# Transposed activations leave PSUM through VectorE instead of ScalarE, in an attention and mixture-of-experts layer on eight cores

## Chip, cores and metric

One Trainium2 chip, all 8 NeuronCores, one launch. The metric is the device time of the slowest core in microseconds (us). The cores run the same program on different rows of the input and don't talk to each other.

## What is computed

`x` is 4 x 4096 x 2048 in float32. Every core gets 2048 of the 16384 tokens (half a sequence).

```python
x = x + layernorm(attn(layernorm(x)))
x = x + layernorm(ffn(layernorm(x)))

# attn: q, k, v = x wq^T, x wk^T, x wv^T; rope on q, k; 16 heads, 4 kv heads, dh 128
#       linear attention with a decaying 128 x 128 state per head, chunk after chunk:
scores = einsum('bhid,bhjd->bhij', qi, ki) * diag
o      = einsum('bhij,bhje->bhie', scores, vi) + einsum('bhid,bhde->bhie', qi * q_dec, kv)
kv     = blk * kv + einsum('bhjd,bhje->bhde', ki * k_dec, vi)
#       output times wo^T
# ffn:  softmax router over 8 experts, top 2; h = silu(x W1^T) * (x W3^T); y = h W2^T,
#       weighted and summed, plus one shared expert
```

## The kernel before

Everything runs in groups of 512 tokens (`GRP`), four tiles of 128 tokens (`TPG`).

**Stage A, 0 to about 1260 us.** Eight groups. The first four (`is_pre`, "pre groups") work only on k, v and the state, for the tokens that stand ahead of this core's own. The last four ("main groups") also compute q, scores and output. A group goes: K projection with rope (`rope_dve`: three VectorE instructions, L479, L481, L484, and one or two on GpSimd, L487, L493), V projection (moved out by VectorE at L570), transposes of k (L580, moved out by ScalarE at L587 into `k_tok_s`), in main groups the Q projection with rope, then `ln_late()`, then four chunks of attention. In a chunk, GpSimd scales k (`kt_s`, L669), the state is decayed (L679 on VectorE, L682 on GpSimd), TensorE multiplies (L688) and VectorE adds (L697); main groups first compute scores (L622), mask them on VectorE (L632, `st_s`), and make the output (L642, L648, moved out by ScalarE at L658).

The layer norm of the next group is spread over the present one: `ln_early` loads a tile (ScalarE's DMA queue, L264), takes its statistics on VectorE (L362, L367), finishes them on ScalarE (L372, L377) and VectorE (L382), and normalises on ScalarE into bfloat16 (L389). `ln_late` calls `transpose_tile` for each of the four tiles.

**Stage A2, about 1260 to 1800 us.** Output projection (`a2_outproj`), then `a2_tile`: layer norm, residual, second layer norm, `transpose_tile` for four tiles into `xn2T_s`, router logits (L279 with `gwT_s`, moved out at L808) and the gate chain (L316 to L353), and the store of `xn2T_s` to HBM (SyncE's DMA queue, L258). The projection of group g+1 is emitted ahead of `a2_tile(g)`.

**Stage B, from about 1800 us.** The experts: two passes over 1024 tokens, TensorE busy throughout. `transpose_tile` isn't used here.

**`transpose_tile`** turns one tile (128 tokens x 2048) in two halves. A half is eight 128 x 128 transposes on TensorE (L401) into `psT`, which is 128 x 1024 bfloat16, one whole PSUM bank, and one instruction (L407) that moves the bank to SBUF. There is one `psT`, shared with the transposes of k, so the next half can't begin before L407 has read the bank:

```python
R.emit("tensor", go, reads=[b_src, b_ident], writes=[bpsT], inc=s_pe)
act(lambda s_, _h=half: s_.activation(..., psT[:]..., AF.Copy), [bpsT], [b_dstT])
```

**What sets the order.** Nothing schedules. `R.emit` appends each instruction to its engine's list, in the order of the Python code, with the semaphore waits that the buffers' last writer and readers ask for. Engines work through their lists strictly in that order. `act`, `vec`, `pool` append to ScalarE, VectorE, GpSimd; `sync_dma`, `act_dma`, `wt_dma` append a DMA to the lists of SyncE, ScalarE, GpSimd.

`transpose_tile` is called 48 times (32 tiles in stage A, the first four of them ahead of everything, and 16 in stage A2), so L407 runs 96 times.

Of the kernel before, what the change touches and what calls it, by code (L numbers as in the profile page):

```python
# [10 lines left out]
AF = mybir.ActivationFunctionType  # L11
# [134 lines left out]
def build_program(cfg: Cfg):  # L146
# [43 lines left out]
    with ExitStack() as OUT:  # L190
# [14 lines left out]
        psT = e(nc.psum_tensor("psT", [128, 1024], BF16))  # L205
# [77 lines left out]
        def vec(fn, reads=(), writes=()):  # L283
            R.emit("vector", fn, reads=list(reads), writes=list(writes), inc=s_dv)

        def act(fn, reads=(), writes=()):
            R.emit("scalar", fn, reads=list(reads), writes=list(writes), inc=s_ac)
# [106 lines left out]
        def transpose_tile(src_ap, b_src, dstT, b_dstT, tt, ntiles):  # L394
            dv = dstT[:].rearrange("p (k t) -> p k t", k=16)
            for half in range(2):
                def go(t_, _h=half):
                    inst = None
                    for kk in range(8):
                        k = _h * 8 + kk  # L400
                        inst = t_.transpose(psT[:, kk * 128:(kk + 1) * 128],  # L401
                                            src_ap[:, k * 128:(k + 1) * 128],
                                            ident_s[:])
                    return inst
                R.emit("tensor", go, reads=[b_src, b_ident], writes=[bpsT],
                       inc=s_pe)
                act(lambda s_, _h=half: s_.activation(  # L407
                    dv[:, _h * 8:(_h + 1) * 8, tt * 128:(tt + 1) * 128],
                    psT[:].rearrange("p (k t) -> p k t", k=8), AF.Copy),
                    [bpsT], [b_dstT])  # L410

        vec(lambda v: v.memset(eps_s[:], EPS), [], [b_eps])
# [8 lines left out]
        with ExitStack() as PA:  # L421
# [78 lines left out]
            def ln_steps(ga2):  # L500
                is_pre2 = ga2 < cfg.n_pre
                g2 = ga2 if is_pre2 else ga2 - cfg.n_pre
                src_x2 = xpre_in if is_pre2 else x_in
                def a1_load(tt):
                    xts, bx = x_t[tt % 3], b_xt[tt % 3]
                    row0 = g2 * GRP + tt * 128
                    act_dma(d_x0 if tt % 2 == 0 else d_x1, xts[:],
                            src_x2.ap()[row0:row0 + 128, :], writes=[bx])
                def a1_apply(tt):
                    xts, bx = x_t[tt % 3], b_xt[tt % 3]  # L510
                    ln_apply(xn1_t[tt % 4][:], xts[:], bx, b_xn1[tt % 4],
                             tt % 4)
                def st(tt):
                    ln_stats_staged([(x_t[tt % 3][:], b_xt[tt % 3], tt % 4)])
                early = [
                    lambda: (a1_load(0), a1_load(1), st(0)),
                    lambda: (st(1), a1_apply(0), a1_load(2)),
                    lambda: (st(2), a1_apply(1), a1_load(3)),
                    lambda: (st(3), a1_apply(2)),
                    lambda: (a1_apply(3),),  # L520
                ]
                def late():
                    for tt in range(TPG):
                        transpose_tile(xn1_t[tt % 4][:], b_xn1[tt % 4],
                                       xn1T_s, b_xn1T, tt, TPG)
                return early, late
# [213 lines left out]
        with ExitStack() as PA2:  # L740
# [34 lines left out]
            def a2_tile(g):  # L775
# [21 lines left out]
                for tt in range(TPG):  # L797
                    xts, bx = x2_t[tt % 4], b_x2[tt % 4]
                    ln_apply(xn2_t[tt % 2][:], xts[:], bx, b_xn2[tt % 2], tt % 4)
                    transpose_tile(xn2_t[tt % 2][:], b_xn2[tt % 2], xn2T_s,  # L800
                                   b_xn2T_t[tt], tt, TPG)
# [259 lines left out]
```

How the kernel before makes its waits and increments, by code:

```python
            @getattr(self.block, name)  # L136
            def _(en, _batch=batch):
                for waits, fn, inc, n in _batch:
                    for s_, v_ in waits:
                        en.wait_ge(s_.h, v_)
                    inst = fn(en)
                    if inc is not None:
                        inst.then_inc(inc.h, n)
# [87 lines left out]
            @block.sync  # L231
            def _(sy):
                for s_ in dma_sems:
                    if s_.v:
                        sy.wait_ge(s_.h, s_.v)
                sy.nop().then_inc(s_bar.h, 1)
                sy.wait_ge(s_bar.h, tgt)
            @block.gpsimd
            def _(g):
                g.wait_ge(s_po.h, s_po.v)
                g.nop().then_inc(s_bar.h, 1)
                g.wait_ge(s_bar.h, tgt)
# [1 line left out]
                @getattr(block, name)  # L244
                def _(en, _es=es):
                    en.wait_ge(_es.h, _es.v)
                    en.nop().then_inc(s_bar.h, 1)
                    en.wait_ge(s_bar.h, tgt)
# [749 lines left out]
            @block.sync  # L998
            def _(sy):
                sy.wait_ge(s_out.h, s_out.v)
```

## Time and profile before

| | |
|---|---|
| timed runs | 5535.51 and 5665.43 us, median 5600.47 |
| profiled execution, slowest core | 4952.99 us |
| its span (first to last instruction) | 4951.4 us |
| spans of the eight cores | 4915.5 to 4951.4 us |
| mean granted TensorE clock | 0.889 to 0.896 of full speed |

The profile page is of the slowest core. All times below are us from the start of its span. PE is TensorE's matmul row, PEld its weight loads, DVE is VectorE, ACT ScalarE, POOL GpSimd, SP SyncE; ACTq and SPq are the DMA issues from those engines' queues. "L407" is line 407 of the kernel. In a timeline a row gives start, duration, engine, line, operation, output and inputs, count, and in brackets how long the engine had been idle and what ended that.

### The profile page before, as it was taken

To read this page: it belongs to the slowest core of one execution; us is meant where nothing else is said; L and a number is where in the kernel's file an instruction comes from. 1 tells how busy PE (TensorE), PEld (TensorE's weight loads), DVE (VectorE), ACT (ScalarE), POOL (GpSimd) and SP (SyncE) were. 2 spreads that over 40 slices of the span, in tenths; PEclk is the share of its full clock that TensorE was granted. 3 is DMA by queue.
4 is the path that set the end of the run, shared out by engine and by line. 5 is a ranking of instruction groups with operands and counts; after the bars stand their busy time and mean duration, and the time that the engine had idled before them with its cause. 6 is when DMAs were issued, how large, how long until landed. Compare 5 with 4: busy or idle time off the path is not lost.

```text
span 4951.4 us, 52323 instructions; the slowest of 8 cores (4915.5 to 4951.4 us)
## 1 busy us (share of the span) xinstructions
PE 3940.0 (80%) x19328; PEld 1868.3 (38%) x19328; DVE 1378.8 (28%) x2132; ACT 642.8 (13%) x882; POOL 781.0 (16%) x633
## 2 busy tenths in 40 slices
PE   3433367667844439999999999999899999999992
PEld 1222243334322214444444444444344444444441
DVE  3333354445133320022112211222302212221235
ACT  2111121221122221100000000000020000000000
POOL 1222243244000001111111111101011111111100
PEclk8666678788866669999999999999899999999996
DMA  5444413221444357766786668667866776677663
GB/s 119 106 106 105 101 71 124 90 73 52 187 153 153 152 116 81 78 69 77 77 85 67 75 72 85 70 92 86 169 69 77 84 79 69 77 81 82 69 94 127
DMA packets 725796, 470.07 MB, mean 95 GB/s; under 512 B 593200, under 2 KB 701744, under 8 KB 704048
## 3 DMA queue, kind: packets, MB, share of 16 engines
q0 software_dynamic: 690512, 244.38, 45.6%
q1 hardware_dynamic: 25824, 155.23, 8.5%
q10 hardware_dynamic: 9216, 67.11, 4.0%
q8 instruction: 164, 2.69, 0.2%
q14 instruction: 80, 0.66, 0.0%
HBM read 643.94 MB, written 67.11 MB: 144 GB/s over the span
## 4 chain that ended last, share of the span: by engine, by line
PE 74%; DMA 8%; DVE 7%; issue 5%; ACT 3%; POOL 2%; DVEq 0%; ACTq 0%; POOLq 0%; SPq 0%
PE ps L279 70%; DMA wq_buf<-wqT 2%; DVE mv_s L362 2%; PE psT L401 2%; DVE M_s L697 1%; DMA out<-x2b_t 1%; DMA wo_buf<-scr_wo 1%; ACT xn1T_s L407 1%; POOL kt_s L669 1%; DVE st_s L632 1%; ACT xn_t L389 1%; DMA x_t<-x 1%; POOL M_s L682 1%; DMA x_t<-xpre 1%; DMA xn2T_h<-scr_xn2T 1%
## 5 line engine op out<-in xcount | busy, mean ns | idle before, releaser
L279 PE MATMUL ps<-xn2T_h,w_buf 128*128 128x512 bf16 x9216 | 2004.6, 381 | 65.0 <-DMA xn2T_h<-scr_xn2T 37.2
L279 PEld LDWEIGHTS ps<-xn2T_h,w_buf 128*128 128x128 bf16 x9216 | 904.3, 98 | 1162.3 <-issue 83.1
L279 PE MATMUL ps<-w_buf,h_s 128*128 128x512 bf16 x4608 | 997.5, 379 | 10.2 <-DVE h_s L893 10.1
L893 DVE TENSOR_TENSOR h_s<-silu_t,ps 128x512 bf16<-128x512 f32 x288 | 198.2, 688 | 1911.8 <-PE ps L279 1857.4
L279 PEld LDWEIGHTS ps<-w_buf,h_s 128*128 128x128 bf16 x4608 | 449.8, 98 | 556.5 <-issue 17.7
L935 DVE SCALAR_TENSOR_TENSOR y_s<-ps,dw_s,y_s 128x512 f32<-128x512 f32 x480 | 360.4, 751 | 479.9 <-PE ps L279 479.9
L270 POOL DMA_DIRECT2D w_buf<-w1T x142 | 162.3, 1143 | 1957.1 <-PE ps L279 1231.5
L401 PE MATMUL psT<-ident_s,xn_t 128*128 128x128 bf16 x768 | 93.5, 298 | 402.4 <-ACT xn_t L389 213.2
L889 ACT ACTIVATE silu_t<-ps 128x512 f32<-128x512 f32 x288 | 172.0, 597 | 1686.5 <-PE ps L279 1611.9
L279 PE MATMUL ps<-wo_buf,o_g 128*128 128x512 bf16 x1024 | 226.9, 385 | 61.2 <-DMA wo_buf<-scr_wo 61.2
L279 PE MATMUL ps<-xn1T_s,wq_buf 128*128 128x512 bf16 x1024 | 228.1, 386 | 6.8 <-DVE rtmp L484 6.8
L401 PEld LDWEIGHTS psT<-ident_s,xn_t 128*128 128x128 bf16 x768 | 71.7, 134 | 424.5 <-issue 423.8
L270 POOL DMA_DIRECT2D w_buf<-w2T x70 | 61.3, 876 | 944.6 <-PE ps L279 754.1
L270 POOL DMA_DIRECT2D w_buf<-w3T x142 | 162.5, 1144 | 300.0 <-PE ps L279 261.4
L279 PE MATMUL ps<-wvT_s,xn1T_s 128*128 128x512 bf16 x512 | 125.9, 409 | 90.4 <-DVE v_s L570 82.7
L279 PEld LDWEIGHTS ps<-wo_buf,o_g 128*128 128x128 bf16 x1024 | 101.3, 99 | 185.6 <-issue 68.5
L697 DVE TENSOR_TENSOR M_s<-M_s,ps 128x512 f32<-128x512 f32 x128 | 88.1, 688 | 239.7 <-PE ps L688 146.7
L279 PEld LDWEIGHTS ps<-xn1T_s,wq_buf 128*128 128x128 bf16 x1024 | 101.5, 99 | 131.9 <-issue 16.0
L362 DVE BATCH_NORM_STATS2 mv_s<-x_t 128x6 f32<-128x512 f32 x192 | 127.1, 689 | 74.1 <-DMA x_t<-xpre 41.5
L889 ACT ACT_TABLE_LOAD x18 | 23.1, 1283 | 929.4 <-PE ps L279 917.0
L688 PE MATMUL ps<-v_s,kt_s 128*128 128x128 bf16 x512 | 60.4, 290 | 104.5 <-POOL kt_s L669 96.2
L279 PE MATMUL ps<-xn1T_s,wkT_s 128*128 128x512 bf16 x512 | 122.5, 403 | 19.5 <-DVE rtmp L484 17.9
(79 smaller groups left out, 1879.0 us busy)
## 6 DMA issues: line engine op xcount, KB each, us to landing
w_buf<-w1T POOLq DMA_DIRECT2D x142, 512.0 KB, 7.9
w_buf<-w3T POOLq DMA_DIRECT2D x142, 512.0 KB, 8.2
w_buf<-w2T POOLq DMA_DIRECT2D x70, 1024.0 KB, 9.4
x_t<-x ACTq DMA_DIRECT2D x32, 1024.0 KB, 6.4
wq_buf<-scr_wq SPq DMA_DIRECT2D x32, 1024.0 KB, 4.9
wo_buf<-scr_wo SPq DMA_DIRECT2D x16, 2048.0 KB, 8.0
x_t<-xpre ACTq DMA_DIRECT2D x16, 1024.0 KB, 4.9
scr_x<-x_t SPq DMA_DIRECT2D x16, 1024.0 KB, 3.9
```

The source lines that it names most:

```text
L270: R.emit("gpsimd", lambda g_: g_.dma_start(out=dst_ap, in_=src_ap), reads=list(reads), writes=list(writes), inc=sem, inc_n=16, pre_waits=pw)
L279: inst = t_.matmul(_ap, l, r_, start=(i == 0), stop=(i == n - 1))
L362: vec(lambda v, _i=i, _s=src_ap, _o=o: v.bn_stats(mv_s[:, _o + _i * 6:_o + (_i + 1) * 6], _s[:, _i * 512:(_i + 1) * 512]), [b_src], [b_mv[ ...
L389: act(lambda s: s.activation(dst_ap, src_ap, AF.Identity, bias=mv_s[:, o + 2:o + 3], scale=mv_s[:, o + 1:o + 2]), [b_src, b_mv[slot]], [b_ ...
L401: inst = t_.transpose(psT[:, kk * 128:(kk + 1) * 128], src_ap[:, k * 128:(k + 1) * 128], ident_s[:])
L407: act(lambda s_, _h=half: s_.activation(dv[:, _h * 8:(_h + 1) * 8, tt * 128:(tt + 1) * 128], psT[:].rearrange("p (k t) -> p k t", k=8), AF ...
L632: vec(lambda v, _bk=bk: v.tensor_tensor(st_s[:, _bk * 512:(_bk + 1) * 512], ps[_bk][:, :], ddiag_s[:, _bk * 512:(_bk + 1) * 512], ALU.mult ...
L688: inst = t_.matmul(ps[_bk][:, hh * 128:(hh + 1) * 128], kt_s[:, h * 128:(h + 1) * 128], v_s[:, _c * 512 + (h // NKVG) * 128: _c * 512 + (h ...
L697: vec(lambda v, _h0=h0, _bk=bk: v.tensor_tensor(M_s[:, _h0 * 128:(_h0 + 4) * 128], M_s[:, _h0 * 128:(_h0 + 4) * 128], ps[_bk][:, :], ALU.a ...
L889: act(lambda s, _pp=pp, _l=tpl: s.activation(silu_t[:, 0:_l], ps[_pp][:, 0:_l], AF.Silu), [bps[pp]], [b_silu])
L893: v.tensor_tensor(h_s[:, _i * THF + _t0: _i * THF + _t0 + _l], silu_t[:, 0:_l], ps[_pp + 1][:, 0:_l], ALU.mult),
L935: v.scalar_tensor_tensor(_y, ps[_pp][:, :], dw_s[:, _t * 16 + _e: _t * 16 + _e + 1], _y, ALU.mult, ALU.add),
```

## The change

`transpose_tile` moves `psT` out with VectorE's `tensor_copy` instead of ScalarE's `activation` with `Copy`. Source, destination, types and dependencies are the same; nothing else in the kernel changes.

```diff
                 R.emit("tensor", go, reads=[b_src, b_ident], writes=[bpsT],
                        inc=s_pe)
-                act(lambda s_, _h=half: s_.activation(
+                vec(lambda v, _h=half: v.tensor_copy(
                     dv[:, _h * 8:(_h + 1) * 8, tt * 128:(tt + 1) * 128],
-                    psT[:].rearrange("p (k t) -> p k t", k=8), AF.Copy),
+                    psT[:].rearrange("p (k t) -> p k t", k=8)),
                     [bpsT], [b_dstT])
```

Where the instruction stands in VectorE's list, in a pre group (`mv_s` is the layer-norm statistics, `M_s` the attention state, `blkbc_s` its decay):

```order
 L367 BN_AGGR mv_s<-mv_s 128x2
 L382 SCALAR_TENSOR_TENSOR mv_s<-mv_s 128x1
+L407 COPY xn1T_s<-psT 128x8x128 x8
 L679 TENSOR_TENSOR M_s<-M_s,blkbc_s 128x512
 L697 TENSOR_TENSOR M_s<-M_s,ps 128x512 x2
```

The eight copies of the group stand between the last statistics instruction of tile 3 and the first decay of the state, in all four pre groups.

VectorE's list in a main group (`rtmp_1` is rope's intermediate, `st_s` the masked scores):

```order
 L481 TENSOR_TENSOR rtmp_1<-ps,sin_s 64x512
 L484 TENSOR_TENSOR rtmp_1<-ps,sin_s 64x512
+L407 COPY xn1T_s<-psT 128x8x128 x8
 L632 TENSOR_TENSOR st_s<-ps,ddiag_s 128x512 x4
 L679 TENSOR_TENSOR M_s<-M_s,blkbc_s 128x512
```

Here they stand behind the rope of the last head and ahead of the mask of the first chunk, in three of the four main groups (the last has no next group to transpose for).

ScalarE's list in stage A2, one group, before (`xn_t` is the normalised tile, `lg_s` the router logits):

```order
L377 ACTIVATE mv_s<-mv_s 128x1 x4
L389 ACTIVATE xn_t<-x_t,mv_s 128x2048
L407 ACTIVATE xn2T_s<-psT 128x8x128 x2
L389 ACTIVATE xn_t<-x_t,mv_s 128x2048
L407 ACTIVATE xn2T_s<-psT 128x8x128 x2
L389 ACTIVATE xn_t<-x_t,mv_s 128x2048
L407 ACTIVATE xn2T_s<-psT 128x8x128 x2
L389 ACTIVATE xn_t<-x_t,mv_s 128x2048
L407 ACTIVATE xn2T_s<-psT 128x8x128 x2
L320 ACTIVATE lg_s<-lg_s 128x8 x4
```

And the same stretch of ScalarE's list in the changed kernel:

```order
L377 ACTIVATE mv_s<-mv_s 128x1 x4
L389 ACTIVATE xn_t<-x_t,mv_s 128x2048 x4
L320 ACTIVATE lg_s<-lg_s 128x8 x4
L136 UNCONDITIONAL_BRANCH
L771 ACTIVATE attn_g<-ps 128x512 x16
```

The four normalisations now follow each other on ScalarE, without the moves between them; the eight moves of the group stand on VectorE, between L382 and L808. The number and order of TensorE's, GpSimd's and SyncE's instructions are the same as before.

## Rows read from the trace of the kernel before

**Rows 1.** What ended TensorE's idle time before transposes, whole span (us, times)

```profile
  ACT xn_t L389: 213.2, 17
...
  ACT xn1T_s L407: 161.3, 56
...
  ACT xn2T_s L407: 22.2, 16
```

**Rows 2.** Timeline of stage A2, first group

```profile
1413.88 1.01 PE L401 MATMUL psT<-ident_s,xn_t 128*128 128x128 bf16 x8 [36.41 <-ACT xn_t L389]
...
1416.26 1.01 PE L401 MATMUL psT<-ident_s,xn_t 128*128 128x128 bf16 x8 [1.38 <-ACT xn2T_s L407]
...
1418.35 2.08 ACT L389 ACTIVATE xn_t<-x_t,mv_s 128x2048 bf16<-128x2048 f32 x1
...
1420.68 1.01 PE L401 MATMUL psT<-ident_s,xn_t 128*128 128x128 bf16 x8 [3.40 <-ACT xn_t L389]
...
1436.70 1.01 PE L401 MATMUL psT<-ident_s,xn_t 128*128 128x128 bf16 x8 [1.37 <-ACT xn2T_s L407]
...
1437.86 1.02 ACT L407 ACTIVATE xn2T_s<-psT 128x1024 bf16<-128x1024 bf16 x1 [1.41 <-PE psT L401]
1438.22 0.17 DVE L808 COPY lg_s<-ps 128x8 f32<-128x8 f32 x1 [25.99 <-PE ps L279]
...
1438.96 0.32 SPq L258 DMA_DIRECT2D scr_xn2T<-xn2T_s  x1
...
1459.03 57.55 PE L279 MATMUL ps<-wo_buf,o_g 128*128 128x512 bf16 x256 [19.21 <-DMA wo_buf<-scr_wo]
```

**Rows 3.** Nearest VectorE instructions, 0 to 1800 us, by form

```profile
L570 DVE CAST v_s<-ps 128x512 bf16<-128x512 f32 x32 | 22.1, 692 | 71.6 <-PE ps L279 71.0
...
L808 DVE COPY lg_s<-ps 128x8 f32<-128x8 f32 x16 | 2.7, 167 | 106.2 <-PE ps L279 106.2
```

**Rows 4.** Timeline of a V projection: TensorE waits for VectorE's move

```profile
215.06 1.49 DVE L570 CAST v_s<-ps 128x512 bf16<-128x512 f32 x2
...
215.90 9.54 PE L279 MATMUL ps<-wvT_s,xn1T_s 128*128 128x512 bf16 x32 [17.02 <-DVE v_s L570]
```

**Rows 5.** Timeline of the first pre group's layer norm

```profile
122.49 4.06 ACT L389 ACTIVATE xn_t<-x_t,mv_s 128x2048 bf16<-128x2048 f32 x2
...
122.79 0.69 DVE L679 TENSOR_TENSOR M_s<-M_s,blkbc_s 128x512 f32<-128x512 f32 x1
126.46 1.00 ACT L407 ACTIVATE xn1T_s<-psT 128x1024 bf16<-128x1024 bf16 x1
...
127.71 1.01 PE L401 MATMUL psT<-ident_s,xn_t 128*128 128x128 bf16 x8 [16.69 <-ACT xn1T_s L407]
...
142.49 1.01 PE L401 MATMUL psT<-ident_s,xn_t 128*128 128x128 bf16 x8 [1.43 <-ACT xn1T_s L407]
...
144.03 0.69 DVE L697 TENSOR_TENSOR M_s<-M_s,ps 128x512 f32<-128x512 f32 x1 [20.55 <-PE ps L688]
```

**Rows 6.** Timeline of the start: the first V projection

```profile
83.59 16.04 PE L279 MATMUL ps<-wvT_s,xn1T_s 128*128 128x512 bf16 x64 [7.66 <-DMA wvT_s<-wvT]
```

**Rows 7.** Timeline of the first main group behind Q

```profile
681.10 0.68 DVE L484 TENSOR_TENSOR rtmp<-ps,sin_s 64x512 f32<-64x512 f32 x1
...
681.23 0.61 PE L401 MATMUL psT<-ident_s,xn_t 128*128 128x128 bf16 x8 [1.38 <-ACT xn1T_s L407]
...
685.29 1.01 PE L401 MATMUL psT<-ident_s,xn_t 128*128 128x128 bf16 x8 [1.43 <-ACT xn1T_s L407]
...
695.08 1.01 PE L401 MATMUL psT<-ident_s,xn_t 128*128 128x128 bf16 x8 [1.46 <-ACT xn1T_s L407]
...
696.62 0.69 DVE L632 TENSOR_TENSOR st_s<-ps,ddiag_s 128x512 bf16<-128x512 f32 x1 [14.84 <-PE ps L622]
```

**Rows 8.** State instructions on VectorE, whole span (ns min/median/max)

```profile
L679 DVE TENSOR_TENSOR M_s<-M_s,blkbc_s x64: 680/692/3146, 122.8 to 1243.6; 128x512 f32<-128x512 f32 x64
```

**Rows 9.** Eleven transpose stretches; this is the eighth (us, busy, PEclk, DMA)

```profile
1413.00:1439.00 26.00, 9.38 (x112) 7.70 (x112) 0.51 (x4) 14.86 (x12) 0.00 (x0) 0.50 0.00 0
```

## Prediction

> **What bounds the kernel now.** I read the page first: its slices show TensorE nearly always busy in stage B, which never calls `transpose_tile`, and well under half busy in stages A and A2, where all 96 moves out of `psT` stand. Then I asked what TensorE waits for at its transposes: 213.2 us for the normalised tile, 161.3 and 22.2 us for the move out of `psT` [rows 1]. These waits matter only where the transposes are themselves on the path to the end, so I went through the timeline at three kinds of place. With one `psT` a half tile is a closed loop: eight transposes, hand over, move, hand back. In a pre group it takes 2.44 us: the six periods from 127.71 to 142.49 [rows 5]. That is 1.01 of transposes, 1.02 of move, and 0.41 of the two hand-overs; 0.15 of these lie ahead of the move (1436.70 + 1.01 to 1437.86 [rows 2]), 0.26 behind it.
>
> **The price of the move on VectorE, d.** No row of before shows VectorE reading bfloat16 from PSUM, so d is bounded. By elements: 8 take 0.167 us and 512 take 0.692 [rows 3], so 1.04 ns each, and 1024 would take 1.22 us. By bytes: the 512 float32 of L570 are the same 2 KB per partition, one whole bank, as `psT`'s 1024 bfloat16, and take 0.69. I take 0.69, the nearest row in what is read, and keep 1.22 as the other end. The hand-back to TensorE I leave at 0.26. The V projection's first move ends at 215.06 + 0.69 = 215.75 and TensorE starts at 215.90 [rows 4], 0.15, so 0.26 is not too kind; 0.1 less in 92 loops would be 9 us more gain.
>
> The Trainium skill (VectorE: DVE Perf Modes, "The perf-mode tier table") says that a copy with an operand in PSUM still reaches up to two elements a cycle if its types are 16 bit; its cycle formula gives an estimate of 0.66 us for this copy, and 1.19 without that mode. By the first figure the sum below would be some 3 us larger, by the second it would be about 7 us. The same page says that ScalarE sits closer to PSUM, which speaks against the move; no run here shows either yet.
>
> **Stage A2, four groups.** ScalarE's list now has the normalisation of tile 1 (2.08 us, L389 at 1418.35) behind both moves of tile 0, and the next transposes wait for it until 1420.68 [rows 2]. So a tile takes 6.8 us where the loops need 4.9. In the changed kernel the four normalisations follow each other, one each 2.08 us, well ahead of TensorE's two loops a tile; `xn2_t` has two buffers, so the third only waits for the first tile's transposes. What remains is the loop of 1.01 + 0.41 + d: 2.11 us (2.64 at the other end). From the first to the eighth half it is 1436.70 - 1413.88 = 22.82 us now, and 7 x 2.11 = 14.8 (18.5) after. Gain 8.0 (4.3). The eighth move then ends 1.16 + d = 1.85 (2.38) after its transposes start, instead of 2.18 (1437.86 + 1.02). Two things follow. SyncE's store of `xn2T_s` (1438.96) waits for that move, and behind it in SyncE's list stand the loads of `wo_buf` for which TensorE sits idle 19.21 us until 1459.03 [rows 2]. In groups 0 and 1 this is the path: it moves by 8.0 + 0.3 = 8.3 (4.1). In groups 2 and 3 no projection follows, and the path goes through L808 and the gate chain. L808 starts 1.52 us after the eighth transposes do; on VectorE it now stands behind the eighth move, at 1.85 (2.38), so here the gain is 8.0 - 0.3 = 7.7 (3.4). Together 2 x 8.3 + 2 x 7.7 = 32.0 us (15.0).
>
> **Stage A, pre groups, four times.** ScalarE's first move stands behind the last two normalisations (4.06 us from 122.49), at 126.46, though its transposes ended long ago. VectorE is free when it now starts L679, at 122.79 [rows 5]. The first move is therefore at 122.79, and the second transposes at 122.79 + d + 0.26 = 123.74 instead of 127.71: 4.0 earlier (3.4). Six loops take 6 x 2.11 = 12.7 instead of 14.8: 2.1 more (at the other end 15.8, 1.1 less). Against this L679, hidden under the transposes until now, stands behind the eight moves: the state's first addition (L697) starts 1.54 after the eighth transposes now, and will start 1.16 + d + 0.69 + 0.17 = 2.71 (3.24) after them; costs 1.2 (1.7). The 0.69 is L679; the 0.17, for the hand-over between two dependent instructions, is an estimate from the length of the smallest copy [rows 3]. Net 4.9 (0.6) a group, 19.6 (2.4) in four. The chain behind it (state, weight casts on GpSimd's queue, rope) starts from that addition and moves as a whole.
>
> The very first transposes, ahead of group 0, gain 6 us by the same working, but the first V projection waits for the DMA of its weights until 83.59, 7.66 idle [rows 6], and that load waits only for the one ahead of it in GpSimd's queue. This gain is worth nothing.
>
> **Stage A, main groups, three times.** Here VectorE is the busy one. The rope of the last head ends at 681.10 + 0.68 = 681.78, and the first move waits for it, so the second transposes start at 681.78 + d + 0.26 = 682.73 instead of 681.23: 1.5 late (2.0). Behind that, the first loops are short because the transposes take 0.61, at the higher clock; from 685.29 on they take 1.01 [rows 7]. Now six loops take 13.85. After: two at 1.71 and four at 2.11, 11.9 (at the other end one at 2.24 and five at 2.64, 15.4). The eighth transposes start 0.5 earlier (3.6 later). The mask L632, now 1.54 behind them, needs the eighth move ahead of it on VectorE: 1.85 (2.38). So it starts about where it did: 0.2 earlier (4.5 later). In three groups nothing (13.5 lost). What queues behind the waiting moves on VectorE is only this mask and what depends on it; GpSimd's part of rope is already fed.
>
> **The sum.** 32.0 + 19.6 + 0 = 51.6 us, against 15.0 + 2.4 - 13.5 = 3.9 at the other end. On the profiled execution, 4952.99 us with a span of 4951.4, that gives 4901, 1.0% less. The two timed runs are 12 to 14% above the profiled one, with 130 us between them; I can't read from the trace why. The saved time is made of moves and hand-overs in places where TensorE is idle, so I take it as the same number of microseconds there: 5600.47 - 51.6 = 5549 us.
>
> **Rivals.**
> - *The move costs by elements, 1.22 us.* For it: every VectorE row of 512 elements takes about 0.69 whatever its types [rows 3]. Against it: all of those have a float32 operand. Gain 3.9, 5597 us.
> - *The clock rises.* In a transpose stretch of stage A2 TensorE is granted 0.50, the lower level of 1.2 GHz [rows 9]; transposes then take 1.01 instead of 0.61. A tighter loop is busier, and if it were granted the higher level of 2.4 GHz, 7 loops in each of four A2 groups and four pre groups would be 0.40 shorter: 22 us more, 5526 us. Against it: in main groups the clock fell after two loops of 2.03 us [rows 7], which is as tight as the new one.
> - *Slower: the moves are held beside GpSimd.* The longest L679 took 3.15 us against a median of 0.69 [rows 8]; it stood beside GpSimd's scaling of k (L669). In main groups that instruction runs during the transposes. A move held like L679 loses 2.46 us, three times 7.4. It decides only if d is also by elements: 3.9 - 7.4 is 3.5 us slower, 5604 us. Without it the change turns to a loss from d = 1.26 on, since 47.7 us of gain go over 0.53 us of d. Against it: L632, which reads PSUM, took its usual 0.69 [rows 7]. The Trainium skill (SBUF — State Buffer, on the shared port pair) says that a VectorE instruction blocks on GpSimd only with two SBUF inputs or in a mode with two ports, which a read of PSUM can't use; by that rule this rival is out and nothing else changes.
>
> **How the numbers follow.** Forecast 0.70, by elements 0.16, clock 0.08, slower 0.06. The costs alone span 5526 to 5604 (with quicker hand-backs some 9 us lower). The time is compared with a median of two runs 130 us apart, so as much as half of that, 65 us, goes on either side: 5450 to 5650. A measurement of this kernel can tell about 2% from no change, 112 us. No case reaches that in either direction; what I leave to faster (0.09) and slower (0.05) is the spread of the runs, more on the side of the gain.
>
> **What would show it.** In the changed profile: L407 on VectorE at 0.69 (or 1.22); loops of 2.1 us in the pre groups and A2; four L389 of A2 back to back; TensorE's wait at L401 for the normalised tile down by three gaps of about 2 us a group; the second transposes of main groups about 1.5 us late; the idle time before the `wo_buf` projection unchanged near 19 us, which says that the gain was passed on; stage B as long as before. The forecast is wrong if L407 takes over 1.2 us, if the A2 stretches don't shorten from 25 to about 17 us, or if stage B or the weight loads grow by what the first 1800 us lose.

## Result and the profile after

| | before | after |
|---|---|---|
| timed runs, median (lowest to highest) | 5380.85 us (4951.39 to 5665.43), 10 runs | 5283.59 us (4893.72 to 5603.52), 11 runs |
| ratio of the runs, 95% interval | | 0.9901 (0.9870 to 0.9931) |
| profiled execution, its span | 4952.99 us, 4951.4 us | 4916.87 us, 4915.3 us |
| spans of the eight cores | 4915.5 to 4951.4 us | 4873.4 to 4915.3 us |

The forecast ratio, 5549 / 5600.47, was 0.9908. The change makes the kernel 1.0% faster. That is less than the 2% that this measurement calls different, though the interval of the ratio lies wholly below 1. The median of 5283.59 us lies outside the range that I gave. The medians are high because many executions lose 200 to 700 us to a lower clock on one die or both, in either kernel; the ratio leaves those out.

First the waits of TensorE (profiled core; us in total, times, longest), in answer to [rows 1]:

```profile
PE psT L401 <- ACT xn_t L389: 170.2, 5, 44.7
PE psT L401 <- DVE xn1T_s L407: 129.0, 56, 18.9
PE psT L401 <- DVE xn2T_s L407: 27.5, 28, 1.0
```

The wait for the normalised tile fell from 213.2 us in 17 cases to 170.2 in 5: the twelve that went are the three later tiles of four A2 groups. What is left is one wait a group and the start. The wait for the move out of `psT` in stage A fell from 161.3 to 129.0. In A2 it comes 28 times instead of 16, for 27.5 us instead of 22.2, because the twelve gaps that the normalised tile ended now end with a move.

The move itself, by the view of `psT` (ns, min/median/max):

```profile
L407 DVE COPY xn1T_s<-psT x64: 690/691/693, 38.4 to 1022.5; 128x1024 bf16<-128x1024 bf16 x64
L407 DVE COPY xn2T_s<-psT x32: 690/691/693, 1399.2 to 1735.0; 128x1024 bf16<-128x1024 bf16 x32
```

This settles the price, d = 0.69 us, in all 96 moves. No move was held beside GpSimd, though in main groups L669 ran beside them (the row at 652.00 in the view of the main group below). 1024 bfloat16 cost what 512 float32 cost [rows 3]. The Trainium skill's rule (VectorE: DVE Perf Modes, "The perf-mode tier table") that a 16 bit copy from PSUM reaches two elements a cycle agrees with the trace. The estimate by its cycle formula was 0.66, and the trace shows 0.691. That ScalarE sits closer to PSUM did not make it the quicker one here: 1.02 against 0.69.

Stage A2, first group, timeline of the profiled core, in answer to [rows 2]:

```profile
1398.13 1.01 PE L401 MATMUL psT<-ident_s,xn_t 128*128 128x128 bf16 x8 [36.06 <-ACT xn_t L389]
1399.25 0.69 DVE L407 COPY xn2T_s<-psT 128x1024 bf16<-128x1024 bf16 x1 [3.14 <-PE psT L401]
...
1400.09 1.01 PE L401 MATMUL psT<-ident_s,xn_t 128*128 128x128 bf16 x8 [0.94 <-DVE xn2T_s L407]
1401.20 2.09 ACT L389 ACTIVATE xn_t<-x_t,mv_s 128x2048 bf16<-128x2048 f32 x1 [1.23 <-PE psT L401]
...
1412.03 1.01 PE L401 MATMUL psT<-ident_s,xn_t 128*128 128x128 bf16 x8 [0.95 <-DVE xn2T_s L407]
...
1413.83 0.32 DVE L808 COPY lg_s<-ps 128x8 f32<-128x8 f32 x2
1413.99 0.32 SPq L258 DMA_DIRECT2D scr_xn2T<-xn2T_s  x1
...
1435.96 14.32 PE L279 MATMUL ps<-wo_buf,o_g 128*128 128x512 bf16 x53 [20.72 <-DMA wo_buf<-scr_wo]
```

The hand-back is to be read in the first rows: the move ends at 1399.25 + 0.69 = 1399.94 and TensorE starts at 1400.09, 0.15 later, where ScalarE's took 0.26. The third normalisation starts at 1401.20, after the second transposes; it waits for its buffer, not behind the moves. Its tile's transposes start at 1406.10, long after it has ended. First to eighth transposes take 1412.03 - 1398.13 = 13.90 us; before it was 22.82, forecast were 14.8. L808 stands 1.80 behind the eighth transposes (forecast 1.85). Then the gain is handed on: TensorE still idles 20.72 us for `wo_buf`, on core 2; before the change it was 18.37 on that core and 19.21 on the core of [rows 2].

The first pre group, in answer to [rows 5]:

```profile
111.95 4.06 ACT L389 ACTIVATE xn_t<-x_t,mv_s 128x2048 bf16<-128x2048 f32 x2
...
112.25 0.69 DVE L407 COPY xn1T_s<-psT 128x1024 bf16<-128x1024 bf16 x1
...
113.08 1.01 PE L401 MATMUL psT<-ident_s,xn_t 128*128 128x128 bf16 x8 [12.31 <-DVE xn1T_s L407]
...
125.23 1.01 PE L401 MATMUL psT<-ident_s,xn_t 128*128 128x128 bf16 x8 [1.01 <-DVE xn1T_s L407]
...
126.77 0.69 DVE L407 COPY xn1T_s<-psT 128x1024 bf16<-128x1024 bf16 x1 [1.69 <-PE ps L688]
127.38 0.68 DVE L679 TENSOR_TENSOR M_s<-M_s,blkbc_s 128x512 f32<-128x512 f32 x1
128.24 0.69 DVE L697 TENSOR_TENSOR M_s<-M_s,ps 128x512 f32<-128x512 f32 x1 [0.17 <-DVE M_s L679]
```

The first move now stands right behind the statistics. Six loops take 12.15 us (14.78 before, 12.7 forecast), so a loop is 2.03, not 2.11. The eighth move starts 1.54 behind its transposes, not 1.16: the view puts that on TensorE's next matmuls (L688). So L697 starts 3.01 behind the eighth transposes where I had 2.71, and 1.54 before.

The first main group behind Q, in answer to [rows 7]:

```profile
648.59 0.69 DVE L484 TENSOR_TENSOR rtmp<-ps,sin_s 64x512 f32<-64x512 f32 x1
649.31 0.69 DVE L407 COPY xn1T_s<-psT 128x1024 bf16<-128x1024 bf16 x1
...
650.14 0.61 PE L401 MATMUL psT<-ident_s,xn_t 128*128 128x128 bf16 x8 [2.80 <-DVE xn1T_s L407]
...
652.00 3.60 POOL L669 TENSOR_TENSOR kt_s<-k_tok_s,kdecbc_s 128x2048 bf16<-128x2048 bf16 x1
652.54 0.69 DVE L407 COPY xn1T_s<-psT 128x1024 bf16<-128x1024 bf16 x1 [0.93 <-PE psT L401]
...
661.48 1.01 PE L401 MATMUL psT<-ident_s,xn_t 128*128 128x128 bf16 x8 [1.01 <-DVE xn1T_s L407]
...
662.67 0.69 DVE L407 COPY xn1T_s<-psT 128x1024 bf16<-128x1024 bf16 x1 [1.33 <-PE psT L401]
663.27 3.07 DVE L632 TENSOR_TENSOR st_s<-ps,ddiag_s 128x512 bf16<-128x512 f32 x4
```

The first move waits for the rope, and the idle time ahead of the second transposes is 2.80 us where it was 1.38: 1.4 late, as forecast (1.5). Then six loops take 11.34 instead of 13.85 (forecast 11.9), and the mask stands 1.79 behind the eighth transposes (1.85).

**By stage.** Below, the mean over eight cores of the time between TensorE's first matmuls of one kind and the next, in before and its two repeats, and in the two repeats of after described in the next section. The first profile of after is left out, for the stretches at a lower clock that the last section describes; its mean span of 4893.0 us is 46 below before:

| stretch | before (3 runs) | after (2 runs) | difference, times | forecast |
|---|---|---|---|---|
| pre group, first transposes to K projection | 66.6 | 61.2 | -5.4, 4 times | -4.9 |
| main group, first transposes to scores | 16.7 | 15.7 | -1.0, 3 times | -0.2 |
| A2 group, first transposes to router | 23.6 | 14.7 | -8.9, 4 times | -8.0 |
| start to first main group's K projection | 552.0 | 529.9 | -22.1 | -19.6 |
| from there to the first output projection | 712.7 | 713.2 | +0.5 | 0 |
| stage A2 | 551.5 | 520.1 | -31.4 | -32.0 |
| stage B | 3122.5 | 3121.9 | -0.7 | 0 |
| whole span | 4938.6 | 4885.0 | -53.6 | -51.6 |

### The profile page after: what moved, and what is told of

The parts are those of the page before. It is cut to its first block, busy times and chain, and to the rows that moved or that the text cites. A ratio compares the mean times of both kernels' runs of the same rounds, so it can differ in the third digit from the quotient of the medians.

```text
span 4915.3 us, 52021 instructions; the slowest of 8 cores (4873.4 to 4915.3 us)
## 1 busy us (share of the span) xinstructions
PE 3952.9 (80%) x18984; PEld 1878.0 (38%) x19328; DVE 1444.1 (29%) x2228; ACT 546.0 (11%) x786; POOL 781.1 (16%) x633
## 4 chain that ended last, share of the span: by engine, by line
PE 74%; DVE 8%; DMA 8%; issue 5%; POOL 2%; ACT 1%; DVEq 0%; ACTq 0%; SPq 0%; POOLq 0%
PE ps L279 71%; DVE mv_s L362 2%; DMA wq_buf<-wqT 2%; PE psT L401 2%; DVE M_s L697 1%; DMA wo_buf<-scr_wo 1%; DMA out<-x2b_t 1%; DMA x_t<-x 1%; DVE st_s L632 1%; POOL kt_s L669 1%; DVE xn1T_s L407 1%; POOL M_s L682 1%; DMA x_t<-xpre 1%; PE ps L642 1%; DMA xn2T_h<-scr_xn2T 1%
## 5 line engine op out<-in xcount | busy, mean ns | idle before, releaser
L279 PE MATMUL ps<-w_buf,h_s 128*128 128x512 bf16 x4517 | 1015.8, 385 | 15.6 <-DVE h_s L893 10.5
L401 PE MATMUL psT<-ident_s,xn_t 128*128 128x128 bf16 x768 | 94.1, 300 | 332.3 <-ACT xn_t L389 170.2
L279 PE MATMUL ps<-xn1T_s,wq_buf 128*128 128x512 bf16 x1004 | 238.3, 399 | 10.2 <-DVE rtmp L484 8.6
L279 PE MATMUL ps<-wvT_s,xn1T_s 128*128 128x512 bf16 x504 | 124.2, 407 | 80.0 <-DVE v_s L570 77.7
L688 PE MATMUL ps<-v_s,kt_s 128*128 128x128 bf16 x512 | 60.4, 291 | 109.4 <-POOL kt_s L669 95.7
L697 DVE TENSOR_TENSOR M_s<-M_s,ps 128x512 f32<-128x512 f32 x128 | 88.1, 688 | 159.4 <-POOL M_s L682 67.7
L642 PE MATMUL ps<-st_s,v_s 128*128 128x128 bf16 x256 | 54.3, 305 | 100.1 <-DVE st_s L632 100.1
```

Source lines behind the costliest of these rows:

```text
L279: inst = t_.matmul(_ap, l, r_, start=(i == 0), stop=(i == n - 1))
L401: inst = t_.transpose(psT[:, kk * 128:(kk + 1) * 128], src_ap[:, k * 128:(k + 1) * 128], ident_s[:])
L642: t_.matmul(ps[_bk][:, hh * 128:(hh + 1) * 128], v_s[:, _c * 512 + (h // NKVG) * 128: _c * 512 + (h // NKVG + 1) * 128], st_s[:, h * 128:( ...
L688: inst = t_.matmul(ps[_bk][:, hh * 128:(hh + 1) * 128], kt_s[:, h * 128:(h + 1) * 128], v_s[:, _c * 512 + (h // NKVG) * 128: _c * 512 + (h ...
L697: vec(lambda v, _h0=h0, _bk=bk: v.tensor_tensor(M_s[:, _h0 * 128:(_h0 + 4) * 128], M_s[:, _h0 * 128:(_h0 + 4) * 128], ps[_bk][:, :], ALU.a ...
```

## Experiments

**Before and after once more.** The profiled execution of after gained 36 us, not 52, and TensorE lost time in it at places that the change doesn't touch (last section). So both files ran again, unchanged, first in one pair and later in another.

> The kernel before, unchanged. In the changed kernel's trace every pair of cores had some 120 to 180 us in stage A at a granted clock near 0.81, between the two usual levels, and six of eight cores had one Q projection of 69.1 us where 59.6 is usual; the trace of before has none of this. Theory A (such stretches come and go and belong to the chip, not to the change): this run shows them on some cores too, or its profile differs from the first one in them. Theory B (the change brings them): none here, all four Q projections of every core near 59.6 us. The ratio to before is 1.000 by both, within 0.4%.

> The changed kernel, unchanged. Theory A: the cores without a stretch at 0.81 have spans near 4870 us, 60 us under before's; the stretches are elsewhere than in the first profile, or missing. Theory B: again six or more of eight cores with one Q projection of 69 us. Ratio to before 0.990 by both; 0.988 if no core is disturbed.

> The kernel before a third time. By theory A a profile of it can have the stretch at 0.81 on a pair of cores too; two profiles had none. Spans of the cores without it 4915 to 4955 us.

> The changed kernel a third time, for the ratio and for the stretches at a granted clock of 0.81, which its first profile had on all eight cores and its second on none. Theory A (they come and go): some pairs of cores or none; ratio to before 0.988 to 0.990.

Measured: e2 against before 0.9879 (0.9858 to 0.9901). Slowest cores 4953.0 and 4959.5 us for the repeats of before, 4900.9 and 4894.7 for those of after. No ratio was had for e1, e11 and e12, so their spans stand in for it. Neither repeat of before nor of after had a stretch at a clock of 0.81 (last section). The dies' medians in e12 and e11:

```profile
die 0 (median of its cores): 4930.4 us, clock 0.893
die 1 (median of its cores): 4947.6 us, clock 0.892
```

```profile
die 0 (median of its cores): 4876.4 us, clock 0.899
die 1 (median of its cores): 4887.3 us, clock 0.899
```

54 and 60 us apart. The effect of the change is 52 (e1 to e2) to 58 us (e12 to e11) by the means of the cores, and what was missing in the first profile is not part of it: none of the repeats lacks it.

**The move on VectorE in one kind of group only.** `transpose_tile` gets one more argument; the three kernels differ in where it is true. The move is then at L408, ScalarE's at L413.

```diff
-        def transpose_tile(src_ap, b_src, dstT, b_dstT, tt, ntiles):
+        def transpose_tile(src_ap, b_src, dstT, b_dstT, tt, ntiles, on_dve):
...
+                if on_dve:
+                    vec(lambda v, _h=half: v.tensor_copy(...
+                else:
+                    act(lambda s_, _h=half: s_.activation(...
```

e3 has it true in the first transposes and the pre groups, e4 in the main groups, e5 in stage A2.

> VectorE moves psT only for the transposes of the pre groups (40 of 96 moves, the first eight among them); the others are ScalarE's as before. By the working of the prediction, with the hand-back as the changed kernel's trace has it, each of the four stretches from a pre group's second transposes to the next K projection is 4.2 to 5.6 us shorter and nothing else changes: 19 to 22 us, ratio 0.996. Rival (the gain is given back in the weight casts on GpSimd's queue, which follow): under 5 us, ratio 0.999.

> VectorE moves psT only in the three main groups that transpose (24 of 96 moves). The prediction said nothing to gain or lose: from first transposes to scores 15.6 instead of 16.6 us, and the chunks as before, so 0 to 3 us, ratio 1.000. Rival (VectorE as the busy engine there loses): Q projection or chunks longer by some us a group, ratio 1.002 or more, without any stretch at a granted clock of 0.81.

> VectorE moves psT only in stage A2 (32 of 96 moves). By the loops, each stretch from the first transposes to the router's matmuls goes from 23.6 to 14.8 us, four times 8.9, so 36 us, ratio 0.993. Rival (part of it is eaten by later waits for the wo_buf loads, which then start earlier and could take longer): under 25 us, ratio 0.995 or more.

Measured: e3 0.9947 (0.9929 to 0.9965), e5 0.9938 (0.9914 to 0.9962). e4 has no ratio; its lowest run was 4944.81 us, where before's lowest in the two sets were 4953.28 and 4969.05. Means of the cores: e3 takes 528.2 us to the first main group (before 552.0), e5 516.8 us in stage A2 (551.5), and their other stages lie within 4 us of before. e4 takes 715.6 us in the main groups (712.7); the surplus is on two cores with a stretch at a clock of 0.81 (last section), and the other six have 712.9. TensorE's waits in e5, on core 4 (us, times, longest):

```profile
PE psT L401 <- ACT xn_t L389: 171.5, 5, 44.8
PE psT L401 <- ACT xn1T_s L413: 171.2, 56, 26.3
...
PE psT L401 <- DVE xn2T_s L408: 27.4, 28, 1.0
```

The waits for `xn_t` fall to five with the A2 moves alone, and stage A's wait for ScalarE's move stays. What follows: the gain is the pre groups' and A2's. By whole spans (mean of the cores) e3 gives 24.4 us (4914.2) and e5 29.2 (4909.4), together 53.6, which is what the whole change gives. That the two add so exactly is luck: in e5 stage A2 alone gained 34.6, and 5.9 of it are missing because stage A, whose code is that of before, took longer (three profiles of before differ by up to 4 us in such a stage). So e3 came out above the 19 to 22 us expected and e5 below the 36. The main groups give nothing either way, as e4's expectation had it.

**A2's order without VectorE.** Is it the engine, or the order on ScalarE? e6 leaves all moves on ScalarE and puts the normalisation of tile 1 ahead of tile 0's moves:

```diff
+                norm(0)
+                norm(1)
                 for tt in range(TPG):
-                    xts, bx = x2_t[tt % 4], b_x2[tt % 4]
-                    ln_apply(xn2_t[tt % 2][:], xts[:], bx, b_xn2[tt % 2], tt % 4)
                     transpose_tile(xn2_t[tt % 2][:], b_xn2[tt % 2], xn2T_s,
                                    b_xn2T_t[tt], tt, TPG)
+                    if tt + 2 < TPG:
+                        norm(tt + 2)
```

> ScalarE keeps all moves; in stage A2 the normalisation of a tile is emitted one tile earlier, so ScalarE's list no longer puts it between the moves of one tile and the transposes of the next. Theory 1 (in A2 the place in ScalarE's list and the shorter move share the gain): a tile's period goes from 6.8 to about 5.5 us, since the second normalisation still delays one move by 0.7, and the stretch from first transposes to router goes from 23.6 to about 19.7; 4 us a group, 16 in all, ratio 0.997. Theory 2 (only the list counts, the speed of the move nothing): 14.8 us as in the changed kernel, ratio 0.993. Theory 3 (only the speed counts): no gain.

Timeline of its first A2 group, core 4:

```profile
1415.04 1.01 PE L401 MATMUL psT<-ident_s,xn_t 128*128 128x128 bf16 x8 [33.89 <-ACT xn_t L389]
1416.79 1.00 ACT L407 ACTIVATE xn2T_s<-psT 128x1024 bf16<-128x1024 bf16 x1
...
1418.05 1.01 PE L401 MATMUL psT<-ident_s,xn_t 128*128 128x128 bf16 x8 [1.99 <-ACT xn2T_s L407]
...
1420.13 2.08 ACT L389 ACTIVATE xn_t<-x_t,mv_s 128x2048 bf16<-128x2048 f32 x1
...
1420.48 1.01 PE L401 MATMUL psT<-ident_s,xn_t 128*128 128x128 bf16 x8 [1.43 <-ACT xn2T_s L407]
...
1422.12 1.01 ACT L407 ACTIVATE xn2T_s<-psT 128x1024 bf16<-128x1024 bf16 x1
```

TensorE never waits for `xn_t` inside the group. But in three of the four tiles a normalisation still holds the move behind it: the transposes at 1420.48 end at 1421.49, and their move starts only at 1422.12, as the normalisation of 1420.13 ends. The stretch is 19.3 us, as the first theory of the expectation had it (19.7): of the 8.9 that the change gains, 4.3 come from the order alone, and 4.6 need the other engine (a quicker loop, and no normalisation ahead of a move; e6 does not part these two). Stage A2 took 538.3 us (551.5 before, 520.1 after). Its lowest run was 4936.75 us, where before's in the same set was 4969.05; no ratio was had.

**The length of the move.** e7 splits it in two copies of 512 elements, e8 does it twice (first and second diff):

```diff
-                vec(lambda v, _h=half: v.tensor_copy(
-                    dv[:, _h * 8:(_h + 1) * 8, tt * 128:(tt + 1) * 128],
-                    psT[:].rearrange("p (k t) -> p k t", k=8)),
-                    [bpsT], [b_dstT])
+                for q in range(2):
+                    vec(lambda v, _h=half, _q=q: v.tensor_copy(
+                        dv[:, _h * 8 + _q * 4:_h * 8 + _q * 4 + 4,
+                           tt * 128:(tt + 1) * 128],
+                        psT[:, _q * 512:(_q + 1) * 512].rearrange(
+                            "p (k t) -> p k t", k=4)),
+                        [bpsT], [b_dstT])
```

```diff
-                vec(lambda v, _h=half: v.tensor_copy(
+                for _ in range(2):
+                    vec(lambda v, _h=half: v.tensor_copy(
...
```

> The changed kernel with each move cut in two copies of 128x512. If a bfloat16 copy out of PSUM handles two elements a cycle, a half takes 0.17 + 0.26 = 0.43 us, and the loop is about 0.25 us longer. If 0.69 is a price with a large fixed part (a bank, whatever its elements), a half takes near 0.6 us, and the loop is 0.5 us longer.

> The changed kernel with every move made twice, one copy behind the other, so that the effective price of a move is 0.61 + 0.69 = 1.30 us. The prediction priced a microsecond of move at 90 us of time and put the point of no gain at 1.26 us; with the hand-back of the trace (0.14 instead of 0.26) that point is at 1.35. Expected: 0 to 10 us faster than before, ratio 0.998 to 1.000. Rival (VectorE has slack, the second copy is hidden): near the changed kernel, ratio 0.991.

The moves of e7 in stage A, core 0 (ns, min/median/max):

```profile
L408 DVE COPY xn1T_s<-psT x128: 423/425/425, 38.5 to 1032.4; 128x512 bf16<-128x512 bf16 x128
```

and one loop in the first pre group, of e7 and then of e8 (x2: two copies in one row):

```profile
117.43 1.01 PE L401 MATMUL psT<-ident_s,xn_t 128*128 128x128 bf16 x8 [1.63 <-DVE xn1T_s L408]
118.62 0.95 DVE L408 COPY xn1T_s<-psT 128x512 bf16<-128x512 bf16 x2 [1.33 <-PE psT L401]
119.72 1.01 PE L401 MATMUL psT<-ident_s,xn_t 128*128 128x128 bf16 x8 [1.28 <-DVE xn1T_s L408]
```

```profile
125.60 1.01 PE L401 MATMUL psT<-ident_s,xn_t 128*128 128x128 bf16 x8 [1.81 <-DVE xn1T_s L408]
126.78 1.49 DVE L408 COPY xn1T_s<-psT 128x1024 bf16<-128x1024 bf16 x2 [1.33 <-PE psT L401]
128.42 1.01 PE L401 MATMUL psT<-ident_s,xn_t 128*128 128x128 bf16 x8 [1.81 <-DVE xn1T_s L408]
```

512 more elements cost 691 - 425 = 266 ns, so 0.52 ns each, half of the 1.04 that VectorE's float32 rows give [rows 3], and 159 ns are fixed. The loop goes from 2.03 to 2.29 and 2.82. On the six cores of each that have no stretch at 0.81 the mean span is 4911.5 us in e7 and 4945.4 in e8, against 4885.0 for after: 26.5 us for 0.26 more in the loop, 60.4 for 0.79. That is 102 and 76 us per us of d, around the 90 of my sum. e8, whose pair takes 1.49 us, is 7 us above before (4938.6). Its expectation, 0 to 10 us below before, missed: it took the pair at 1.30 us. On the line between e8 and after the gain is gone at 0.69 + 0.80 x 53.6 / 60.4 = 1.40 us, an estimate, as the two slopes differ; I had worked out 1.26. What is shown is that with a move of 1.5 us nothing of the gain is left; 7 us on one profile are too few to call it a loss.

**A second bank for the other half.** The loop closes because both halves share one `psT`. During the transposes `ps6`, one of the seven banks of the projections, is free; e9 puts the second half there and keeps VectorE's move, e10 does the same with ScalarE's.

```diff
+        ps6T = ps[6][:].bitcast(BF16)
...
+                bank, b_bank = ((psT[:], bpsT), (ps6T, bps[6]))[half]
...
-                R.emit("tensor", go, reads=[b_src, b_ident], writes=[bpsT],
+                R.emit("tensor", go, reads=[b_src, b_ident], writes=[b_bank],
```

> The changed kernel with a second bank: the second half of a tile goes through the bank of ps6, which is free at these places, so TensorE transposes one half while VectorE moves the other. If the closed loop is what is left, stretches go: A2 first transposes to router from 14.8 to about 8.5 us (then the four normalisations on ScalarE, 2.08 each, bound it), four times 6 = 25; pre groups 6 us each, 25; main groups from 15.7 to about 11, 14 in three. About 60 us less than the changed kernel, ratio to before 0.976. Rival (VectorE at 0.69 a move and TensorE at 1.01 block each other somewhere else, or the chain behind, weight loads and casts, is the bound): under 20 us more than the changed kernel, ratio 0.985 or more.

> Two banks as in the run beside it, but ScalarE makes all moves, as before the change. If the second bank does for ScalarE what it does for VectorE, except that the first move still waits behind the normalisations: pre groups' stretch from second transposes to K projection about 5 us shorter than before, A2's 23.6 goes to about 18 (2.08 + 2.04 of ScalarE per tile), main groups' 16.6 to about 11: 60 us less than before, ratio 0.988. Rival (with two banks the engine does not matter): 0.976 as beside it.

Measured: e9 0.9701 (0.9642 to 0.9760) of before; its lowest run was 4815.35 us, where after's in the same set was 4891.48. e10 has no ratio; its lowest run was 4875.21 us. In e9's profile die 0 had a lower clock, so it is read on die 1 (cores 4 to 7, 4803.3 to 4816.9 us):

```profile
die 0 (median of its cores): 4993.5 us, clock 0.865
die 1 (median of its cores): 4809.9 us, clock 0.908
```

The mean of the four is 4810.0 us. With e10 (mean of all cores 4860.9), before (4938.6) and after (4885.0) it makes a square: the second bank is worth 77.7 us with ScalarE and 75.0 with VectorE, VectorE's move 53.6 with one bank and 50.9 with two. On die 1 alone in all four kernels the bank is worth 84 and 78 us and VectorE's move 54 and 48. Both expectations asked for about 60 us from the bank, and it gave more.

In sum the two gains nearly add, but that is partly chance, for stage by stage they don't. To the first main group VectorE's move alone saves 22 us, the bank alone 40, both 53. In the main groups it is 0, 21 and 16, so there, with two banks, ScalarE did no worse (one profile each, and 5 us are near what cores differ by). In stage A2 it is 31, 17 and 60 (the figures for both are e9's die 1).

The first A2 group in e9 and then in e10, both on core 4:

```profile
1346.71 8.50 ACT L390 ACTIVATE xn_t<-x_t,mv_s 128x2048 bf16<-128x2048 f32 x4
1348.95 1.01 PE L403 MATMUL psT<-ident_s,xn_t 128*128 128x128 bf16 x8 [35.82 <-ACT xn_t L390]
1349.76 1.06 PE L403 MATMUL ps<-ident_s,xn_t 128*128 128x128 bf16 x8
1350.07 0.69 DVE L409 COPY xn2T_s<-psT 128x1024 bf16<-128x1024 bf16 x1 [3.13 <-PE psT L403]
...
1351.15 1.01 PE L403 MATMUL psT<-ident_s,xn_t 128*128 128x128 bf16 x8 [0.34 <-PE ps L403]
...
1355.56 0.61 PE L403 MATMUL psT<-ident_s,xn_t 128*128 128x128 bf16 x8 [0.59 <-ACT xn_t L390]
```

```profile
1353.24 1.01 PE L403 MATMUL psT<-ident_s,xn_t 128*128 128x128 bf16 x8 [35.98 <-ACT xn_t L390]
...
1358.72 1.01 PE L403 MATMUL psT<-ident_s,xn_t 128*128 128x128 bf16 x8 [3.62 <-ACT xn_t L390]
```

In e9 a tile takes 1351.15 - 1348.95 = 2.20 us, about what one half took in after, and it keeps step with the normalisations (four in 8.50). In e10 it takes 5.48: there ScalarE's own list (one normalisation, two moves) holds it for 4.1, and for the other 1.4 ScalarE waits for the first half's transposes, which its normalisation has only just released. VectorE is what lets the second bank work in A2 (router reached after 7.7 us in e9, 18.1 in e10).

## Why the prediction was right, and where it was wrong

**The bound.** Right. The loop through the one bank in the pre groups, and ScalarE's list in A2, were what TensorE waited for; e3 and e5 show each alone, e6 the list without the engine. One reading on the way was wrong: TensorE is not "well under half busy" in stages A and A2. On the core of the page it was busy for 37% of the time to 550 us, 67% in the main groups (550 to 1260) and 49% in A2. The sum did not use it. And the six periods of [rows 5] are 2.46 us on average, the first of them 2.59 and the others 2.44; the sum took their total, 14.8.

**The price d.** Right: 0.691 us by bytes and not by elements, and the rival at 1.22 is out. e7 shows why: 0.52 ns an element.

**The hand-back.** I left it at 0.26 and named 0.1 less as 9 us more, for 92 loops. The sum has only 77 of them (seven hand-backs in each of eleven groups), so 8 us. The hand-back is 0.14 to 0.15, and the loop 2.03 in stage A (1.99 in A2) instead of 2.11. This is the term of the sum that was a little off: seven A2 loops gain 8.9 instead of 8.0, six pre loops 2.6 instead of 2.1. What it brought in A2 and in the main groups did not reach the end: later stretches were longer by about as much.

**Stage A2, forecast 32.0.** Measured 31.4: -8.9 in each of four groups, 35.6, less about 4 behind the router. That it comes so near to 32.0 is therefore luck. In groups 0 and 1 the stretch from router to output projection grew by 0.9 and 0.6 us, and the last group's from router to experts by 1.8. I have not traced why, and it need not be the change: e5, with the same A2 stretches, took 20.5 us from router to output projection, where before took 21.0, e11 21.3 and e2 22.2 (means of the two groups).

**Pre groups, forecast 19.6.** Measured 21.5 in the four stretches and 22.1 to the first main group. In the first group, counted from the last two normalisations, the second transposes start 4.1 us earlier (113.08 - 111.95 against 127.71 - 122.49; forecast 4.0), the six loops save 2.6 (2.1), and the state's addition stands 1.5 later behind them (1.2). Together 5.2, where I had 4.9. The very first transposes gained nothing, as forecast: TensorE waits for the DMAs of `wkT_s` and `wvT_s` instead, and the first V projection starts at 76.9 to 83.6 us on the eight cores before, 78.2 to 83.5 in e2 [rows 6].

**Main groups, forecast 0.** Measured +0.5, and e4 agrees. The part of it right behind Q came out 1.0 us better than before in each of three groups, not 0.2, because the hand-back is quicker; the following stretches were longer, by 0.7 of it between K and V projection. Why is not shown.

**The rivals.** The clock didn't rise: eight transposes of pre and A2 groups take 1.01 us in all the rows of after above, at 1.2 GHz. Over the eight cores of e11, 7% of the single transposes in A2 took 0.22 us, their time at the higher clock, and 6% in before. With the second bank and VectorE it did rise in part: in e9's first A2 group the transposes at 1355.56 take 0.61, and on its die 1 36% of A2's had the higher clock. So part of what the bank gives may be clock. The held move didn't happen: all 96 took 690 to 693 ns. The evidence that I had named against it was none: L632 at 696.62 [rows 7] had no L669 beside it, the last one ran from 684.50 to 688.10.

**What failed: "How the numbers follow".** The step "half of that, 65 us, goes on either side: 5450 to 5650" took two timed runs, 5535.51 and 5665.43, for the kernel's range. But a third execution of the same kernel stood in my own table, the profiled one with 4952.99. With ten runs before's median is 5380.85, and both kernels' runs cover some 700 us; with this little data the range should have reached down to the profiled execution less the gain, 4900. (By its own rule its upper end would have been 5604 + 65 = 5669 and not 5650.) The size of the effect was right (52 us forecast, 54 measured); the absolute time it was hung on was chance. That the ratio of 0.9901 meets the forecast 0.9908 so closely is luck too, as the second pair gave 0.9879. That the difference would stay under 2% held.

## What to carry to other kernels

Before moving work to another engine, write down the closed loop it stands in (producer, hand-over, move, hand-back) and what else is in the list of the engine that it leaves: here about half of A2's gain was only the order of that list. Then ask whether the loop need be closed: a free second bank gave 78 us where the quicker engine gave 54, and both together gave 129. And carry a ratio, not an absolute time, when the runs at hand don't agree with the profiled one.

## What the runs showed of the hardware

**A third clock level, on pairs of cores.** In the first profile of after all eight cores had stretches, 105 to 243 us in sum (105 to 111 of it in stage A, not the 120 to 180 of e1's expectation), at a granted clock of 0.81, between the lower level (0.50, 1.2 GHz) and the full one. The windows of a Q projection on core 7, in after and in e2 (us, busy times, then PEclk, DMA share, GB/s):

```profile
950.00:1020.00 70.00, 67.16 (x261) 27.86 (x259) 38.89 (x61) 6.95 (x7) 36.26 (x30) 0.81 0.29 105
```

```profile
950.00:1010.00 60.00, 53.81 (x262) 24.62 (x261) 37.86 (x57) 6.85 (x7) 38.51 (x32) 1.00 0.35 123
```

The same projection took 69.0 us in the one and 59.6 in the other. The stretches begin at nearly the same time on cores 0 and 1 (68 us), 2 and 3 (910), 4 and 5 (743), 6 and 7 (920), and cost a core some 20 us of full clock (105 x 0.19), cores 2 and 3 about 45. They were absent in before, e1 to e3, e5 and e10 to e12, and stood on one pair of cores in e4, e7 and e8 (4 and 5) and e6 (6 and 7); in e9 cores 0 and 1 had them in many short stretches, cores 2 and 3 for most of the time from 3310 us to the end. As e2 and e11 are the same kernel as after and have none, and e6, with all moves on ScalarE, has them, the change neither suffices for them nor is needed. The Trainium skill (TensorE: Matmul & The Clock Gate, "Seeing it yourself") tells of a third state at 13/16, which is 0.8125, that takes a whole die while its cores run dense matmuls. The level agrees with the trace. That it always takes the whole die and lasts with the load does not: here it came in pairs, mostly for a fraction of the time, and in stage B of e2 all eight cores multiplied for 3120 us without it. The longest timed executions have no trace, so what these profiles show need not hold for them. What sets it off stays open.

**Hand-overs differ by engine.** From the end of a move to the next transposes it took 0.14 to 0.15 us behind VectorE and mostly 0.25 to 0.26 behind ScalarE. From the end of the transposes to the move it took 0.10 to 0.18 to VectorE (1399.14 to 1399.25 and 1401.10 to 1401.28 in after) and 0.09 to 0.16 to ScalarE, where the move waited for nothing else.

**A copy out of PSUM on VectorE.** 1024 bfloat16 per partition 0.691 us, 512 0.425; ScalarE takes 1.02 for the 1024. A second copy queued behind the first adds 0.79 to the loop for 0.69 of its own.
